# Array tiles in both attentions of a Perceiver layer, with splits, norms and engine orders moved

### What does this kernel compute?

```
x = x + xattn(layernorm(x), ctx)          # softmax(q k^T / 4) v, heads of 16, then Wo
x = x + attn(layernorm(x))                # causal, linear, per head:
    feats(t) = max(concat(softmax(t K), softmax(-t K)), 1e-12)
    kv = cumsum(kf[..., None, :] * v[..., None]);  o = (qf . kv) / (qf . cumsum(kf) + eps)
x = x + ffn(layernorm(x))                 # top-8 slot weights alpha, one GRU step on the slots,
                                          # alpha @ slot_values @ wo
```

### Which lines change?

- A and ST: BD holds four heads instead of eight, and every product contracts 64 rows, on the upper or the lower half of the array in turn, into separate PSUM banks.
- AT: 32-column array tiles, one to a batch entry, so only the 32x32 blocks on the diagonal are made. AV: 32x32 array tiles, 68 columns. The same values are thus made by 64 products in place of 16, in both.
- The exact probabilities are written back to PSUM, and VectorE makes the low part from there (before: to SBUF, and GpSimd). The clamp of the features goes from VectorE to GpSimd, the three norms from VectorE to ScalarE. The heads of PV's result are taken by four ScalarE copies of 32 rows, in place of three masked VectorE operations; C1 gathers them by 32 products in place of 8.
- The orders of all engines, the banks, and the order of the loads and stores are new.

```diff
 "act":
+        "P0x": ["xn"], ... "PV": ["o0", "o1", "o2", "o3"], "OS": ["mx", "ohi"], ... "3w": ["al"]
 "dve":
-        ... "PV": ["om", "zx", "mx"], ... "N": ["clamp"]
+        ... "ST": ["plo"], ...
 "pool":
-        "CS": ["clo"], "ST": ["plo"], "PV": ["olo"], ... "N": ["norm"]
+        "CS": ["clo"], "OS": ["olo"], ... "N": ["norm", "clamp"]
 ORDERS "pe":
-        PV.3 AT.2@-1 3s@-2 AT.1@-1 AV.2@-1 C1 3e@-2 AT.3@-1 P2@1 3f@-2 AV.1@-1 3g.0@-2 AV.3@-1 C2 Y.0@-1
...
+        K.2 ST.1 K.3 T.0.0@-1 3b@-2 VB.2 PV.0 3c@-2 A.2 VB.3 ST.2 T.1.0@-1 A.3 3d@-2 T.2.0@-1 T.0.1@-1 PV.1
+        V.1@-1 T.1.1@-1 T.2.1@-1 T.3.0@-1 ST.3 3s@-2 PV.2 AT.0@-1 T.3.1@-1 3e@-2 AT.1@-1 PV.3 AV.1@-1
...
 TensorE, A
-                    for j in range(NQ):
-                        q = BD[0][:, j // 2, b].rearrange("p h q -> p (h q)")[:, j % 2 * P:(j % 2 + 1) * P]
-                        last = mm(out[:, j * SK:(j + 1) * SK], q, ks[0][:, b % 2, j // 2], True, True)
+                    for g in range(2):
+                        for r in range(2):
+                            rows_, lo = slice(64 * r, 64 * (r + 1)), r * 512 + g * SK
+                            last = mm(out[:, lo:lo + SK], BD[0][rows_, g, b].rearrange("p h q -> p (h q)"),
+                                      ks[0][rows_, b % 2, g], True, True)
 ST
-                            k = [ks[n][:, b % 2, g, m * P:(m + 1) * P] for n in range(2)]
-                            q = [BD[n][:, g, b].rearrange("p h q -> p (h q)") for n in range(2)]
-                            split_product(out[:, m * 512 + g * 256:m * 512 + (g + 1) * 256],
-                                          [(k[0], k[1], q[0], q[1])], start=(g == 0), stop=False)
+                            for lo_k, lo_q in ((0, 0), (0, 1), (1, 0)):
+                                for r in range(2):
+                                    rows_, lo = slice(64 * r, 64 * (r + 1)), r * 512 + m * 256 + g * P
+                                    mm(out[:, lo:lo + P], ks[lo_k][rows_, b % 2, g, m * P:(m + 1) * P],
+                                       BD[lo_q][rows_, g, b].rearrange("p h q -> p (h q)"),
+                                       m == g == lo_k == lo_q == 0, False)
 AT
-                    for h in range(4):
-                        last = mm(out[:, h * P:(h + 1) * P], featT[:, c + 1, i, h],
-                                  featT[:, c, i, h], True, True)
+                    for h in range(8):
+                        for b in range(BT):
+                            rows_ = slice(SQ * b, SQ * (b + 1))
+                            last = mm(out[rows_, h * SQ:(h + 1) * SQ], featT[:, 2 * n + 1, h // 4, h % 4, rows_],
+                                      featT[:, 2 * n, h // 4, h % 4, rows_], True, True)
 AV
-                    for h in range(4):
-                        lo = (4 * g4 + h) * (HD + 1)
-                        last = mm(out[:, h * 96:(h + 1) * 96], at_m[:, g4 % 2, h], v1[:, lo:lo + 96], True, True)
+                    for g in range(4):
+                        for b in (2 * p, 2 * p + 1):
+                            for c in range(4):
+                                rows_, h = slice(SQ * b, SQ * (b + 1)), 4 * g + c
+                                lo = b % 2 * 512 + g * AVW
+                                last = mm(out[SQ * c:SQ * (c + 1), lo:lo + AVW], at_m[rows_, h],
+                                          v1[rows_, h * (HD + 1):h * (HD + 1) + AVW], True, True)
 ScalarE, ST
-                    s.activation(pf[:, b % 2].rearrange("p k n -> p (k n)"), bank("ST", b), ACT.Exp)\
+                    s.activation(bank("ST", b), bank("ST", b), ACT.Exp)\
 PV
-                    s.copy(oms[0][:, b], om[:, b % 2]).then_inc(*act_at["S1"].step("ohi", b))
+                    for h in range(4):
+                        rows_ = slice(SQ * h, SQ * (h + 1))
+                        s.copy(om[rows_, b, :, 0:DK + 1],
+                               bank("PV", b)[rows_, 0:4 * 68].rearrange("p (j h d) -> p j h d", j=NQ, h=4)[:, :, h])\
+                         .then_inc(*act_at["S1"].step(f"o{h}", b))
 VectorE, ST
+                    v.tensor_tensor(ps[1][:, b % 2].rearrange("p k n -> p (k n)"), bank("ST", b),
+                                    ps[0][:, b % 2].rearrange("p k n -> p (k n)"), ALU.subtract)\
 GpSimd, N
+                    g.tensor_scalar(f, f, FEAT_EPS, None, ALU.max).then_inc(*pool_at["S2"].step("clamp", c))
```

More of the change, by code:

```diff
@@ L85 @@
     "pool": {
[L86 to L89, removed]
+        "P0": ["rstd", "shift"], "P2": ["qlo"], "P3": ["bdlo"], "P4": ["xres"],
+        "CS": ["clo"], "OS": ["olo"], "C1": ["wv"], "C1e": ["sum"],
+        "L2a": ["rstd", "shift"], "N": ["norm", "clamp"],
+        "3a": ["x2b"], "3x": ["rstd", "shift"], "3h": ["v", "w"], "3S": ["d"],
     },
@@ L117 @@
+        P0@-1 N.3@-3 OS@-2 3a@-4 C1@-2 C1e@-2 3h.0@-4 CS.1@-1
+    """,
+    "sp": """
+        LK@-2 LX@-1 LC.2@-1 SO@-5 LC.3@-1 LC.1@-1 LC.0@-1
     """,
@@ L168, in banks_of @@
     first = BANKS[".".join([kind, *(str(x) for x in args)])]
-    return range(first, first + (2 if kind in ("A", "ST") else 1))
+    return range(first, first + (2 if kind in ("A", "ST", "AV") else 1))
 class Tile:
@@ L200, in __new__, with later @@
         return count
+def later(*counts):
+    return max(counts, key=lambda count: count.rank)
 class Progress:
@@ L253, in bass_perceiver_layer @@
         identb = sb("identb", [P, P], BF16)
-        collapse = sb("collapse", [P, BT, P], F16)
-        mask8 = sb("mask8", [P, 8, SQ], F16)
+        half = sb("half", [P, 1])
+        gather = sb("gather", [P, BT, 4, P], F16)
+        mask4 = sb("mask4", [P, 4, SQ], F16)
         mask_o = sb("mask_o", [P, 4, DK])
@@ L258, in bass_perceiver_layer @@
         mask_c = sb("mask_c", [P, P])
-        half = sb("half", [P, 1])
+        causal = sb("causal", [P, SQ])
         bq4c = sb("bq4c", [P, KD])
@@ L445, in bass_perceiver_layer @@
             (b2r[:], a["fb2"].partition_broadcast(P)),
-            (wo232, a["aWo"]),
+            *[(wo232.rearrange("p (n c e) d -> p n c e d", n=2, c=2)[64 * g2:64 * (g2 + 1), n, :, e],
+               a["aWo"][64 * e:64 * (e + 1), 4 * n + 2 * g2:4 * n + 2 * g2 + 2])
+              for n in range(2) for g2 in range(2) for e in range(2)],
             (wih32, a["fwih"]),
@@ L516, in store, with run @@
                 sp.dma_start(a["out"][t.times(1)], y_out[:]).then_inc(out_st, 16)
-            first = Tile(None, 0)
+            def run(item, t):
+                kind, arg_, off = item
+                if kind == "SO":
+                    store(t)
+                elif kind == "LC":
+                    load_ctx(t, *arg_)
+                elif kind == "LK":
+                    load_kv(t)
+                elif kind == "LX" and not t.first:
+                    load_x(t)
             sp.wait_ge(prep["act"], ACT_PREP)
             sp.wait_ge(prep["dve"], WV2_DONE)
[L521 to L543, removed]
+            turns("sp", sp, run)
             sp.wait_ge(out_st, 16 * tiles)
@@ L593, in before, with norm_factors @@
                 assert n[0] == POOL_PREP, n[0]
[L595 to L599, removed]
-            def power(stage, t, name, n):
-                pool.wait_ge(*dve_at[stage].after(t, "eps"))
+            def norm_factors(stage, t, n):
+                pool.wait_ge(*dve_at[stage].after(t, "neg"))
                 g.tensor_tensor(rstd[:, n:n + 1], vareps[:, n:n + 1], half[:], ALU.pow)\
-                 .then_inc(*pool_at[stage].step(name))
+                 .then_inc(*pool_at[stage].step("rstd"))
+                pool.wait_ge(*pool_at[stage].after(t, "rstd"))
+                g.tensor_tensor(shift[:, n:n + 1], negmean[:, n:n + 1], rstd[:, n:n + 1], ALU.mult)\
+                 .then_inc(*pool_at[stage].step("shift"))
             def run(item, t):
@@ L611, in run @@
                 if kind == "P0":
-                    power("P", t, "rstd", 0)
+                    norm_factors("P", t, 0)
                 elif kind == "L2a":
-                    power("S2", t, "rstd", 1)
+                    norm_factors("S2", t, 1)
+                elif kind == "3x":
+                    norm_factors("S3", t, 2)
                 elif kind == "P2":
@@ L717, in before, with normed @@
                 assert n[0] == ACT_PREP, n[0]
+            def normed(stage, t, src, dst, n):
+                act.wait_ge(*pool_at[stage].after(t, "shift"))
+                s.activation(dst, src, ACT.Identity, bias=shift[:, n:n + 1], scale=rstd[:, n:n + 1])\
+                 .then_inc(*act_at[stage].step("xn"))
             def run(item, t):
@@ L722, in run @@
                 prev = t.shifted(-1)
-                if kind in ("P1", "L2b", "3b"):
+                if kind == "P0x":
+                    if not t.first:
+                        act.wait_ge(*pe_at["P"].after(prev, "xT"))
+                    normed("P", t, x_in[:], xn1[:], 0)
+                elif kind == "L2x":
+                    normed("S2", t, x1[:], xn2[:], 1)
```

(104 more changed lines are left out.)

304 lines of the change are left out of this document (132 added, 172 removed), and 4 rows, old and new, of the table STEPS.

### What did one profiled run look like?

The page is one execution under the profiler, slowest core; times in us unless marked ns, Lnnn a source line. Parts: engine busy times, 40 slices in busy tenths (PEclk is TensorE's granted clock), DMA queues, the critical chain, the costliest instruction groups (busy, mean ns, idle before and its releaser), DMA issues.

```text
span 1949.4 us, 56108 instructions
## 1 busy us (share of the span) xinstructions
PE 1844.7 (95%) x17382; PEld 1520.9 (78%) x17382; DVE 1654.1 (85%) x4066; ACT 1375.5 (71%) x4078; POOL 1252.7 (64%) x1018
## 2 busy tenths in 40 slices
PE   4688999999999999999999999999999999999975
PEld 3566888888888888888888888888888888888853
DVE  4487888999988889998988999888899998988863
ACT  2365777877777778877777877777778877777742
POOL 3464766777666666766666677666666766666622
PEclk8799999999999999999999999999999999999987
DMA  6011011101100100110001101101010110000000
GB/s 231 27 31 31 10 32 34 33 27 32 32 8 32 30 32 27 32 32 18 22 30 32 32 27 32 32 8 32 30 32 27 32 32 11 29 30 33 5 4 6
DMA packets 40599, 60.97 MB, mean 31 GB/s; under 512 B 8928, under 2 KB 18016, under 8 KB 40032
## 3 DMA queue, kind: packets, MB, share of 16 engines
q1 hardware_dynamic: 40544, 60.26, 9.7%
HBM read 55.78 MB, written 4.46 MB: 31 GB/s over the span
## 4 chain that ended last, share of the span: by engine, by line
PE 87%; ACT 5%; DVE 3%; issue 2%; SPq 1%; POOL 1%; DMA 1%; ACTq 0%; POOLq 0%; DVEq 0%
PE psum L1216 77%; PE psum L1401 6%; ACT pf L777 2%; PE psum L1425 1%; PE psum L1283 1%; SPq L479 1%; ACT arg L799 1%; DMA featT<-in_fwih 1%; DVE xn L945 1%; PE psum L1376 0%; ACT ps_hi L775 0%; PE psum L1455 0%; PE psum L1311 0%; ACT ks_hi L756 0%; ACT arg L803 0%
## 5 line engine op out<-in xcount | busy, mean ns | idle before, releaser
L642 POOL TENSOR_TENSOR ps_lo<-pf,ps_hi 128x1024 f16<-128x1024 f32 x128 | 282.6, 2207 | 99.6 <-PE psum L1216 67.5
L799 ACT ACTIVATE arg<-psum,fmx 128x64 f32<-128x64 f32 x1024 | 312.4, 385 | 4.3 <-DVE arg L1081 4.3
L663 POOL TENSOR_TENSOR arg<-arg,fsum 128x1024 f32<-128x1024 f32 x128 | 257.0, 2008 | 71.8 <-DVE fsum L1089 71.8
L799 ACT ACTIVATION_READ_ACCUMULATOR arg<-psum,fmx 128x1 f32 x1024 | 271.5, 278 | 0.0
L633 POOL TENSOR_TENSOR cs_lo<-ctx_in,cs_hi 128x512 f16<-128x512 f32 x128 | 149.9, 1172 | 92.4 <-ACT cs_hi L747 92.4
L756 ACT ACTIVATE ks_hi<-psum,bkc 128x256 f16<-128x256 f32 x256 | 114.0, 525 | 106.0 <-PE psum L1216 106.0
L818 ACT COPY featT<-psum 128x512 f32<-128x512 f32 x256 | 148.9, 640 | 16.5 <-PE psum L1401 16.5
L1013 DVE TENSOR_REDUCE nmax<-psum 128x4 bf16<-128x1024 f32 x128 | 155.4, 1214 | 5.2 <-PE psum L1216 4.3
L775 ACT ACTIVATE ps_hi<-psum 128x1024 f16<-128x1024 f32 x128 | 137.6, 1075 | 21.9 <-PE psum L1216 21.6
L1216 PE MATMUL psum<-featT 128*128 128x128 f32 x1024 | 144.0, 284 | 1.6 <-ACT featT L818 1.6
L1216 PE MATMUL psum<-cs_hi,WK_hi 128*128 128x256 f16 x512 | 141.2, 276 | 3.1 <-POOL cs_lo L633 3.1
(11 more groups left out here) (275 smaller groups left out, 6633.4 us busy)
## 6 DMA issues: line engine op xcount, KB each, us to landing
ctx_in<-in_ctx SPq DMA_DIRECT2D x128, 256.0 KB, 3.2
kv_last<-kv_last_scratch SPq DMA_DIRECT2D x128, 64.0 KB, 1.9
x_in<-in_x SPq DMA_DIRECT2D x32, 128.0 KB, 2.0
out<-y_out SPq DMA_DIRECT2D x32, 128.0 KB, 1.7
arg<-in_aWq SPq DMA_DIRECT2D x1, 1024.0 KB, 4.9
featT<-in_aWk SPq DMA_DIRECT2D x1, 1024.0 KB, 7.1
ctx_in<-in_aWv SPq DMA_DIRECT2D x1, 1024.0 KB, 7.2
arg<-in_aWo SPq DMA_DIRECT2D x1, 1024.0 KB, 9.1
```

What stands on the lines that cost most here:

```text
L642: g.tensor_tensor(ps[1][:, b % 2], pf[:, b % 2], ps[0][:, b % 2], ALU.subtract)\
L663: g.tensor_tensor(f, f, fsum[:, c, 1].rearrange("p h s -> p (h s)").unsqueeze(2) .to_broadcast([P, 16, HD]), ALU.mult).then_inc(*pool_at[" ...
L799: last = s.activation(arg[:, c, h, 1], bank("F", c)[:, h * HD:(h + 1) * HD], ACT.Exp, bias=fmx[:, c, 1, h:h + 1], scale=-1.0, accum_out=fs ...
```

### How long did it take before?

| what | value |
|---|---|
| median of 3 runs | 1949.13 us (1947.74 to 1950.22) |
| profiled execution, its own time | 1951.12 us |
| its span in the profile | 1949.4 us |
| PE (TensorE) busy | 1844.7 us, 95%, 17382 instructions |
| PEld (weight load) busy | 1520.9 us, 78% |
| DVE (VectorE) busy | 1654.1 us, 85% |
| ACT (ScalarE) busy | 1375.5 us, 71% |
| POOL (GpSimd) busy | 1252.7 us, 64% |
| chain that ended last | PE 87%, ACT 5%, DVE 3%, issue 2% |

### What did the forecast say?

TensorE was taken to bound the steady part. Savings of 3.3 us a tile, less 1 to 2, and up to 1 back from waits, gave 2.3 us, times 32, 75 us: 1875 us, range 1785 to 1995.

### Did it help?

The kernel now needs 1.9% more time.

The changed kernel takes 1984.93 us (median of 4 runs, 1984.16 to 1990.29) against 1948.84 us for the kernel before in the same runs: a ratio of 1.0191, with a 95% interval from 1.0171 to 1.0210. Slower by 1.9%: inside the range that was given (1785 to 1995 us), but on the other side of the old time from the 1875 us that were forecast.

The account below looks back on a forecast made before the run.

Parts of the forecast that it names:

- Only what TensorE saves or loses counts, until another engine fills the tile: Steady part: TensorE, busy 575.64 of 580 us, sets the time; VectorE loses more work than it gains, ScalarE stays below 50.
- Up to 1 us back from waits that shorter work on the other engines removes: TensorE's waits in each tile: shorter work on other engines was to remove some, saving up to 1 us a tile.
- Array tiles, halves: Score products on 64-row halves running two at once: 0.6 us saved in four steps, 0.2 in four others, about 3.3 a tile.
- Array tiles, feature attention: Feature attention products: 256 instructions at 0.03 us cost 7.7 us a tile against 7.6 before, so nothing gained; waits may add 1.
- the way to a loss that the prediction named: Tiles do not overlap, 68-column instructions take twice 0.03 us, 3.8 us a tile more: about 2070 us; slower overall had chance 0.24.
- Changes of shape: About twenty steps a tile that begin or end a tiled stretch on TensorE: 0.05 us each, adding 1 us a tile.
- ScalarE: the right load: ScalarE's 42.8 us a tile gain about 5 with small copies and norms, and stay below 50.

### Why was the prediction wrong?

**Main cause.** The forecast was 1875 us; the kernel took 1984.93 us, against 1948.84 before. TensorE's work fell by 4.9 us a tile, from 55.9 us to 51.0 (at the full clock), but its waits rose from 0.4 to 6.0 us, so a tile's round went from 56.33 to 57.05 us, and to 57.45 to 57.65 us where the granted clock was 0.97. What sets that pace is GpSimd's row with the clamp of the features. The clamp went from VectorE, where one took 0.75 us, to GpSimd, where one takes 2.77 us, and there it stands behind each normalisation in GpSimd's list: 22.8 us a tile in which GpSimd has no pause, with TensorE's last transposes of the features waiting at its end. This row closes a loop (projections, exponentials, normalisation and clamp, transposes, and on to the next tile's projections) of 57.05 us. With the clamp left out the changed kernel took 1935.81 us, less than before (ratio 0.9926); with the clamp done twice it took 2386.03 us, 401 more than the changed kernel. So with these orders GpSimd's row sets the pace, and without the clamp the loss is gone.

That the gain is missing too has other causes. Without the clamp a round at the full clock was still 55.36 us, for 50.6 us of TensorE's work: the waits that ended with GpSimd (1.6 us) were gone, but 2.3 us of waits for VectorE's row maximum of the scores and 2.1 us for the rows that ScalarE normalises stayed.

**"Only what TensorE saves or loses counts, until another engine fills the tile": the step that failed.** The other engines were priced by busy time a tile, VectorE and ScalarE under 50 us, and GpSimd, to which the clamp went, was not priced at all. By busy time it would have passed: 38.6 us a tile before, 35.8 after. But an engine that works through a fixed list sets the pace wherever its work between two of TensorE's needs is longer than TensorE's work in the meantime: in the changed kernel's round from 702 to 759 us, GpSimd is idle from 725 to 734 us and has no pause from 702 to 725. The waits that the other engines would make were the term put at nothing; they came to 6.0 us a round.

The Trainium skill, "GPSIMD Engine Reference", section Engine selection, calls GpSimd about twice slower than VectorE for operations with two inputs and roughly at line rate for those with one. Here the clamp, with one input, took 2.77 us against 0.75, so the second does not hold for this form; the measurement decides.

**"Up to 1 us back from waits that shorter work on the other engines removes": wrong in sign.** TensorE waited 0.4 us a round before and waits 6 us after. Even the 64-row halves alone, put into the kernel before with its old orders, took 1.5 us a tile off TensorE's busy time and only 0.45 us off the round (1930.83 us): waits took the rest.

**Array tiles, halves: too much.** 3.3 us a tile were expected of the scores. The halves do run two at once (a pair of 128-column products starts every 0.055 us, as one untiled product did), but each stretch pays for two changes of shape. The transposed scores (ST) save 0.44 us in each of four steps, the scores for the row maximum (A) nothing: 1.8 us a tile in all by the timeline.

**Array tiles, feature attention: too little.** 256 instructions at 0.03 us were to eat the gain. They take 0.011 to 0.013 us each. The two kinds of product fell from 7.6 to about 3.3 us a tile. The spacing of untiled instructions was taken for a floor of all, which it is not. So the way to a loss that the prediction named, array tiles that do not overlap (2070 us), is not what happened; TensorE saved more than the forecast asked for. The Trainium skill, "TensorE: Matmul & The Clock Gate", section Measured speedup vs the span model, gives about 4 ns for each further tile; the trace agrees that tiles overlap, at 11 to 13 ns an instruction with float32.

**Changes of shape: half of what they cost.** 0.05 us each was the estimate; 0.09 to 0.10 us was measured, some 2 us a tile for about twenty, contained in the figures above. The Trainium skill, "TensorEngine Tiling (Array Packing)", Key Properties, says that a change of mode drains the array; these gaps agree.

**ScalarE: the right load, not the cause of the loss.** It was to stay below 50 us and is at 47 us a tile. With one exponential less per score block (4 us a tile) the time stayed at 1984.79 us with the clamp; without the clamp it fell by 22 us.

**What stays open.** Without clamp and second exponentials, and with two waits of TensorE mended, the kernel took 1911.15 us, with a round of 55.2 us against about 51 of TensorE's work. Putting the clamp back on VectorE was tried with one set of places in its order, took 2241.19 us because TensorE waited for late clamps, and so does not tell what a good order would give. Nor was the clamp put on GpSimd with the old orders, so how much of the loss belongs to its place in the new ones is not shown.

### What carries over to other kernels?

When work moves off the engine that sets the pace, price every engine that receives some by the stretch in which the work falls: measured length of the operation there, what stands in the same row, and who waits at its end. Mean busy time did not show it here: the engine with the lowest share, 59%, held the kernel. Here, with the busiest engine's work down by a tenth, the waits on several other engines came to nearly as much, and taking one away gave only the distance to the next: 49 us for the clamp, 22 for four exponentials a tile, then 2, which is within the spread of the runs.

### What did the hardware show that was not expected?

TensorE's waits came with a second price. Before, the granted clock of TensorE was 1.00 through the steady part; in the changed kernel it is 0.97 in 13 of 22 rounds. Windows of the changed kernel with the clamp left out, around the wait of 1.66 us ahead of one product of the feed-forward stage (3d, `psum<-w,hT`, which waits for its PSUM bank) in one tile, and the same wait in the next (busy us and instructions of PE, PEld, DVE, ACT, POOL, then the granted clock):

```profile
698.00:700.00 2.00, 0.34 (x5) 0.06 (x5) 1.97 (x4) 1.97 (x5) 1.86 (x3) 1.00 0.00 0
700.00:702.00 2.00, 2.00 (x22) 1.76 (x23) 1.52 (x7) 1.96 (x3) 0.64 (x1) 0.79 0.00 0
702.00:704.00 2.00, 2.00 (x21) 1.18 (x19) 1.19 (x1) 2.00 (x5) 0.00 (x0) 0.50 0.00 0
704.00:706.00 2.00, 2.00 (x14) 1.51 (x13) 1.08 (x5) 0.49 (x2) 0.00 (x0) 0.86 0.00 0
...
755.00:757.00 2.00, 0.33 (x5) 0.06 (x3) 1.97 (x4) 1.97 (x5) 1.86 (x3) 1.00 0.00 0
757.00:759.00 2.00, 2.00 (x35) 1.82 (x36) 1.51 (x7) 1.96 (x3) 0.63 (x1) 1.00 0.00 0
```

After TensorE had waited, the clock fell to 0.50, the lower of its two levels (1.2 GHz), for a few microseconds; after the same wait in the next tile it did not. That the waits bring the falls is read from this order in time; why one wait does and the next does not is not shown. The two rounds, same instructions:

```profile
699.97:756.95 56.98, 52.26 (x804) 39.87 (x805) 45.27 (x105) 46.88 (x146) 24.78 (x28) 0.97 0.10 28
756.95:812.32 55.37, 50.63 (x804) 38.95 (x805) 45.28 (x105) 46.80 (x146) 24.77 (x28) 1.00 0.11 28
```

Without the clamp a fall costs 1.6 us of a round. In the changed kernel itself, where GpSimd's row sets the pace, it costs 0.4 to 0.6 us (57.45 to 57.65 us against 57.05).
